# Attention: each head's probabilities turned by two smaller transposes in different row halves of the array

## The chip, the cores and the metric

The kernel runs on one core of a Trainium2 chip. The metric is the device time of one execution in microseconds (us), from the first to the last instruction of the program and what lies around it. The engines that matter here are TensorE (PE, with its weight loads shown apart as PEld), VectorE (DVE), ScalarE (ACT), GpSimd (POOL) and SyncE (SP), which issues DMAs.

## The reference, cut to what matters

A two-layer network: a long-convolution mixer, a mixture of experts, a second mixer, then attention and a second mixture of experts, all f32, over 16 batches of 128 tokens with 256 features. The change touches only the attention of the second layer:

```python
NHEADS = 32; KVHEADS = 8; HEAD_DIM = 64                 # S = 128 tokens in a batch
h = _rms(x, ln_w)
q, k, v = ...                                           # h @ wq, h @ wk, h @ wv, heads apart
q, k = _rope(q, k)
scores = jnp.einsum('bqhd,bkhd->bhqk', q, k) / np.float32(np.sqrt(HEAD_DIM))
causal = jnp.tril(jnp.ones((S, S), bool))
scores = jnp.where(causal[None, None], scores, jnp.float32(-1e+30))
attn = jax.nn.softmax(scores, -1)
o = jnp.einsum('bhqk,bkhd->bqhd', attn, v).reshape(B, S, NHEADS * HEAD_DIM)
x = x + o @ wo
```

The mask is causal: a query among the first 64 tokens gives probability zero to every key among the last 64. So of the 128x128 probabilities of a head one quarter (queries 0 to 63, keys 64 to 127) is zero.

## The kernel before, in words

Everything is written out by hand: each engine has its own program, and semaphores alone hold them together. The attention goes over the 16 batches, and a batch over four steps `i` = 0 to 3, each of which handles eight of the 32 heads (two key heads, told apart as `par` 0 and 1, with four query heads `q` each). The function `body(b)` of each engine says in what order a step's pieces stand there, and `steps` runs it over the batches, with those in the middle as a loop. So there are 64 steps, and the pieces of neighbouring steps and batches are interleaved.

On PE a step is: `score` (L1181) multiplies roped queries and keys, with eight heads in two row halves of the array because a head has 64 features; `pv` (L1203) multiplies values with the turned probabilities of the step before, in two column halves of the array; `proj` (L1163, L1169) projects the next batch to queries, keys and values; `w_o` (L1214), in two of the four steps, is the output projection of a batch before; and at the end `p_t` (L1191) turns the probabilities of the step before. Small pieces (L1145, turned features; L1221, gate logits) stand in some of the steps. An ordinary f32 product is shown as two instructions in the profile, a transpose as one.

A transpose takes the probabilities of a head, `SM` (128 queries on the partitions, 128 keys along the row), as its weights, streams a piece of the identity matrix, and leaves keys on the partitions and queries along the row in PSUM. `p_t` before makes eight transposes of 128x128: the four of `par` 0 into PSUM bank 4, then the four of `par` 1 into bank 5. ACT copies bank 4 to `PT[0]` (L863), DVE bank 5 to `PT[1]` (L1641); `pv` waits for both copies (`ta_taken`, `td_taken`).

The probabilities come about so: DVE masks the scores and takes their maxima (`masked`, L1634), ACT takes the exponentials with their sums (`exps`, L852), DVE inverts the sums (`inverse`, L1646), POOL multiplies (`normalized`, L721) and raises `p_ready`. DVE also does the rope products (L1622, L1624), SP swaps their halves by DMA (L468), and POOL adds them (L713, L714). ACT and DVE do their work strictly in the order of `body`.

L1078, which the prediction uses for a comparison, is a small transpose with weights of a single column elsewhere in the program.

Of the kernel before, what the change touches and what calls it, by code (L numbers as in the profile page):

```python
# [65 lines left out]
def program(nc, x, ctx, conv_k, skip, gate_t, gu, dn, sgu, sdn, dvec, lnw, fflnw,  # L66
            wq, wk, wv, wo, wg, w1, w3, w2, cos, sin, out):
    es = ExitStack()
    with es:
# [3 lines left out]
        def sem(name):  # L73
            return es.enter_context(nc.semaphore(name))
# [149 lines left out]
        o += 2048  # L224
        PT = [carve(SCR, o + 512 * par, 4, P) for par in range(2)]; o += 1024
        OT = carve(SCR, o, 16, P); o += 16 * P
# [36 lines left out]
        dve_seq = sem("dve_seq")  # L263
        dve_settled, pool_settled = sem("dve_settled"), sem("pool_settled")
        st_done, ve_ready, rstd_ready = sem("stats_done"), sem("variance_ready"), sem("rstd_ready")
# [499 lines left out]
        def _(act):  # L765
# [95 lines left out]
            def p_t(b, i):  # L861
                act.wait_ge(ta_full, turned(b, i + 1))
                a.copy(PT[0], PS[:, 4, :].rearrange("p (r q) -> p r q", r=4)).then_inc(ta_taken, 1)  # L863

# [54 lines left out]
        def _(pe):  # L919
# [265 lines left out]

            def p_t(b, i):
                for par in range(2):
                    pe.wait_ge(p_ready, b * 8 + (2 * i - 1 + par))
                    need(pe, td_taken if par else ta_taken, turned(b, i))
                    for q in range(4):  # L1190
                        ins = tr(PS[:, 4 + par, q * P:(q + 1) * P], SM[(i - 1) % 2][par][:, q, :], ident[:])  # L1191
                    ins.then_inc(td_full if par else ta_full, 1)

            def pv(b, i):
# [6 lines left out]
                for par in range(2):  # L1201
                    kv = 2 * ((i - 2) % 4) + par
                    ins = mm(PS[par * HD:(par + 1) * HD, 6, :], Vs[:, kv * HD:(kv + 1) * HD],  # L1203
                             PT[par].rearrange("p r q -> p (r q)"), start=True, stop=True)
                ins.then_inc(pv_full, 1)
# [34 lines left out]
            def body(b):  # L1240
                for i in range(4):
# [3 lines left out]
                    if isinstance(b, int) and b == 0 and i == 0:  # L1245
                        pe.wait_ge(x_done, 16)
                    if there(b):
                        score(b, i)
# [35 lines left out]
        def _(dve):  # L1284
# [354 lines left out]
            def p_t(b, i):  # L1639
                dve.wait_ge(td_full, turned(b, i + 1))  # L1640
                v.tensor_copy(PT[1], PS[:, 5, :].rearrange("p (r q) -> p r q", r=4)).then_inc(td_taken, 1)  # L1641

# [32 lines left out]
            mix(1, lambda: None)  # L1675
            dve.wait_ge(consts, CONSTS + 2)

# [80 lines left out]
```

## Time and profile before

| what | us |
|---|---|
| three runs | 1339.6, 1349.35, 1343.15 |
| their median | 1343.15 |
| the profiled execution's own time | 1346.67 |
| its span, first to last instruction | 1345.1 |
| attention stage in it | about 533 to 1045 |

The profile is one execution. Its times count from the span's start. PE in a row is the stream of matmul instructions, PEld their weight loads, which run beside them where the array allows it. Ends of PE instructions are modelled and overlap their successors, so a pace is read from starts: a row that merges several instructions gives the first start, the time from there to the last end, and their number. The shape behind an instruction (128*128, 64*128, 128*64) is the rows and columns of the array that it uses. Idle time stands in brackets at the end of a row, with the instruction that ended it.

### The profile page before, as it was taken

What the parts mean: (1) busy time and instruction counts of PE and PEld (TensorE: products, weight loads), DVE (VectorE), ACT (ScalarE), POOL (GpSimd) and SP (SyncE); (2) the same over time, 40 slices, a digit from 0 to 9 for tenths busy, and PEclk for the clock granted to TensorE, in tenths of its full rate; (3) what the DMA queues carried; (4) which work ended last, traced back from release to release, by engine and by line L of the source; (5) the groups of instructions that cost most, each with busy time, mean ns of one, the idle gap of its engine ahead of it and who ended that gap; (6) DMA issues with size and microseconds to landing.
All of it is one profiled execution on the core that took longest, in us unless ns stands there. A gap on an engine that the chain in (4) does not pass through costs nothing.

```text
span 1345.1 us, 26620 instructions
## 1 busy us (share of the span) xinstructions
PE 1172.8 (87%) x6112; PEld 788.8 (59%) x6113; DVE 802.3 (60%) x2724; ACT 477.6 (36%) x1701; POOL 693.3 (52%) x615
## 2 busy tenths in 40 slices
PE   4998898699949977999999999999988369999992
PEld 2444555466624446777777777777765235555551
DVE  5998544234468984567777777777775213333332
ACT  3000221233310002655555556655555023333331
POOL 5773324155555724546666666666654315454441
PEclk9999789799969977999999999999998679999996
DMA  8447014466693304112222222222224335555557
GB/s 273 109 139 232 34 65 122 108 100 97 97 301 117 117 1 122 44 44 60 68 68 60 60 60 64 64 60 63 62 64 149 85 62 88 86 87 87 90 87 213
DMA packets 115846, 131.37 MB, mean 98 GB/s; under 512 B 14176, under 2 KB 101344, under 8 KB 115552
## 3 DMA queue, kind: packets, MB, share of 16 engines
q1 hardware_dynamic: 93152, 100.60, 26.0%
q0 software_dynamic: 21216, 28.93, 13.2%
q10 hardware_dynamic: 1440, 1.40, 0.5%
q8 instruction: 16, 0.26, 0.1%
q14 instruction: 22, 0.18, 0.0%
HBM read 65.75 MB, written 48.34 MB: 85 GB/s over the span
## 4 chain that ended last, share of the span: by engine, by line
PE 81%; DMA 5%; issue 5%; DVE 4%; SPq 2%; POOL 1%; ACT 1%; POOLq 0%; DVEq 0%; ACTq 0%
PE PS L1099 15%; PE PS L1169 11%; PE PS L966 8%; PE PS L1214 8%; PE PS L1135 7%; PE PS L1181 5%; PE PS L1203 5%; PE PS L1191 4%; PE PS L965 4%; PE PS L1066 3%; PE PS L1163 2%; PE PS L1091 2%; PE PS L1108 2%; PE PS L1054 2%; DMA SCR<-stream 1%
## 5 line engine op out<-in xcount | busy, mean ns | idle before, releaser
L684 POOL DMA_INDIRECT stream<-SCR,row_tokens x114 | 177.1, 1553 | 215.0 <-ACT SCR L839 202.7
L1099 PE MATMUL PS<-WREG,SCR 128*128 x472 | 211.8, 572 | 8.6 <-ACT SCR L816 4.5
L852 ACT ACTIVATE SCR<-SCR 128x128 f32<-128x128 f32 x512 | 198.1, 389 | 14.6 <-DVE SCR L1634 14.6
L721 POOL TENSOR_TENSOR SCR<-SCR 128x512 f32<-128x512 f32 x128 | 133.8, 1064 | 94.9 <-DVE SCR L1646 94.6
L1169 PEld LDWEIGHTS PS<-SCR,WREG 128*128 128x128 f32 x1280 | 155.1, 197 | 37.2 <-issue 30.9
L1169 PE MATMUL PS<-SCR,WREG 128*128 128x128 f32 x1280 | 164.6, 284 | 3.8 <-DVE SCR L1624 2.8
L667 POOL DMA_INDIRECT rows_by_expert<-SCR,POS x96 | 95.2, 992 | 126.1 <-DVE POS L1454 92.1
L1577 DVE COPY SCR<-PS 128x256 f32<-128x256 f32 (+1 forms) x116 | 49.1, 423 | 176.8 <-PE PS L1108 176.8
L1099 PEld LDWEIGHTS PS<-WREG,SCR 128*128 128x128 f32 x472 | 82.3, 194 | 83.4 <-issue 66.9
L1214 PE MATMUL PS<-WOR,SCR 128*128 128x256 f32 x512 | 117.5, 383 | 0.0
L1135 PE MATMUL PS<-WREG,SCR 128*128 (+1 forms) x456 | 117.3, 380 | 0.0
L1634 DVE CUSTOM_DVE_ANT_0 SCR<-PS,SCR 128x128 f32<-128x128 f32 x512 | 112.2, 282 | 8.5 <-PE PS L1181 8.0
L1214 PEld LDWEIGHTS PS<-WOR,SCR 128*128 128x128 f32 x512 | 95.8, 192 | 14.6 <-issue 2.7
L821 ACT ACTIVATE SCR<-PS 128x256 f32<-128x256 f32 (+1 forms) x118 | 42.4, 359 | 162.2 <-PE PS L1099 162.2
L1622 DVE TENSOR_TENSOR SCR<-PS,SCR 128x512 f32<-128x512 f32 x80 | 55.2, 690 | 73.6 <-PE PS L1169 47.3
L852 ACT ACTIVATION_READ_ACCUMULATOR SCR<-SCR 128x1 f32 x512 | 96.3, 188 | 0.0
L1390 DVE TENSOR_TENSOR WOR<-PS,SCR 128x1024 f32<-128x1024 f32 x64 | 77.7, 1220 | 16.7 <-PE PS L966 14.6
L1203 PE MATMUL PS<-SCR 128*64 128x512 f32 x256 | 70.4, 626 | 17.1 <-ACT SCR L863 9.8
L714 POOL TENSOR_TENSOR SCR<-SCR 128x512 f32<-128x512 f32 x64 | 81.4, 1272 | 0.0
L1135 PEld LDWEIGHTS PS<-WREG,SCR 128*128 128x128 f32 (+1 forms) x456 | 77.6, 190 | 6.0
L1641 DVE COPY SCR<-PS 128x512 f32<-128x512 f32 x64 | 43.9, 686 | 59.0 <-PE PS L1191 58.8
L647 POOL TENSOR_TENSOR SCR<-SCR 128x1024 f32 (+1 forms) x32 | 62.6, 1976 | 30.0 <-PE PS L966 27.6
(178 smaller groups left out, 1982.4 us busy)
## 6 DMA issues: line engine op xcount, KB each, us to landing
SCR<-SCR SPq DMA_DIRECT2D x320, 64.0 KB, 2.0
SCR<-rows_by_expert SPq DMA_DIRECT2D x120, 136.5 KB, 2.1
WREG<-in_w SPq DMA_DIRECT2D x32, 256.0 KB, 3.0
WREG<-in_gu SPq DMA_DIRECT2D x16, 352.0 KB
stream<-zrow SPq DMA_DIRECT2D x2, 2176.0 KB, 12.2
WOR<-toeplitz SPq DMA_DIRECT2D x32, 128.0 KB, 2.1
X<-stream SPq DMA_DIRECT2D x8, 512.0 KB, 7.2
SCR<-stream SPq DMA_DIRECT2D x8, 512.0 KB, 8.1
```

The costliest lines, as they stand in the source:

```text
L667: g.indirect_dma_start(out=xs[n][:, :], out_offset=bass.IndirectOffsetOnAxis(ap=pos[:, j, k:k + 1], axis=0), in_=rows[:, j, :], in_offset= ...
L684: g.indirect_dma_start(out=acc[n][u][:, :], out_offset=bass.IndirectOffsetOnAxis(ap=ids[u][:], axis=0), in_=yt[u], in_offset=None, compute ...
L714: g.tensor_tensor(qT[:, 4 * (n - 1):4 * n, :].rearrange("p r q -> p (r q)"), At[n % 2], Bs[n % 2], ALU.add).then_inc(rp_ready, 1)
L721: g.tensor_tensor(s, s, rinv[i % 2][:, par, :].unsqueeze(2).to_broadcast([P, 4, P]), ALU.mult)\
L852: ins = a.activation(s, s, ACT.Exp, bias=nbias[i % 2][:, par, q:q + 1], scale=-1.0, accum_out=rs[i % 2][:, par, q:q + 1])
L966: ins = mm(bank, TZ[u][:, 0:P], kv[u % 2][blk][:, c], start=(blk == 0), stop=True)
L1099: ins = mm(PS[:, 2 + u, 0:2 * inter], xTt[u][:, k, :], up[:, k, ds(e, 1), :].rearrange("p e j -> p (e j)"), start=(k == 0), stop=(k == 1))
L1135: ins = mm(PS[:, 6 + u, 0:D], aTt[u][0:kr, k, :], down[:, k, ds(e[u], 1), :].rearrange("p e j -> p (e j)"), start=(k == 0), stop=(k == 1))
L1169: ins = mm(bank[:, j * P:(j + 1) * P], w[:, k, j * P:(j + 1) * P], hT[:, k, :], start=(k == 0), stop=(k == 1))
L1203: ins = mm(PS[par * HD:(par + 1) * HD, 6, :], Vs[:, kv * HD:(kv + 1) * HD], PT[par].rearrange("p r q -> p (r q)"), start=True, stop=True)
L1214: ins = mm(PS[:, 2, 0:D], OT[:, t, :], WO[:, t, :], start=(t == 0), stop=(t == 15))
L1634: ins = v.tensor_tensor_reduce(SM[i % 2][par][:, q, :], PS[:, par, q * P:(q + 1) * P], maskneg, -(HD ** -0.5), 3e38, ALU.add, ALU.min, nbi ...
```

## The change

On PE, `p_t` turns a head in two instructions. The first, `hi`, takes the last 64 queries with all 128 keys: weights of 64 rows and 128 columns in the array's rows 64 to 127, and 64 streamed columns into bank 5. The second, `lo`, takes the first 64 queries with the first 64 keys: weights of 64 rows and 64 columns in the array's rows 0 to 63, and 64 streamed columns into partitions 0 to 63 of bank 4. The two alternate through the eight heads. All waits now stand ahead of the first of them, and both banks are reported full by the last two. `PT` is one tile: ACT copies bank 4 (64 partitions) into the first 64 queries of all eight heads, DVE bank 5 into the last 64 queries. The quarter that the mask empties is zeroed once by DVE ahead of the stage, and PE waits for that before the first scores. `pv` reads the same values from the same layout as before, by heads.

```diff
-        PT = [carve(SCR, o + 512 * par, 4, P) for par in range(2)]; o += 1024
+        PT = carve(SCR, o, 2, 4, P); o += 1024
...
             def p_t(b, i):
                 act.wait_ge(ta_full, turned(b, i + 1))
-                a.copy(PT[0], PS[:, 4, :].rearrange("p (r q) -> p r q", r=4)).then_inc(ta_taken, 1)
+                a.copy(PT[0:64, :, :, 0:64], PS[0:64, 4, :].rearrange("p (a r q) -> p a r q", a=2, r=4))\
+                    .then_inc(ta_taken, 1)
...
             def p_t(b, i):
+                need(pe, ta_taken, turned(b, i))
+                need(pe, td_taken, turned(b, i))
+                pe.wait_ge(p_ready, b * 8 + 2 * i)
+                settle(pe, pe_settled)
                 for par in range(2):
-                    pe.wait_ge(p_ready, b * 8 + (2 * i - 1 + par))
-                    need(pe, td_taken if par else ta_taken, turned(b, i))
                     for q in range(4):
-                        ins = tr(PS[:, 4 + par, q * P:(q + 1) * P], SM[(i - 1) % 2][par][:, q, :], ident[:])
-                    ins.then_inc(td_full if par else ta_full, 1)
+                        c = slice((4 * par + q) * 64, (4 * par + q + 1) * 64)
+                        s = SM[(i - 1) % 2][par]
+                        hi = tr(PS[:, 5, c], s[64:P, q, :], ident[64:P, 64:P])
+                        lo = tr(PS[0:64, 4, c], s[0:64, q, 0:64], ident[0:64, 0:64])
+                lo.then_inc(ta_full, 1)
+                hi.then_inc(td_full, 1)
...
                     ins = mm(PS[par * HD:(par + 1) * HD, 6, :], Vs[:, kv * HD:(kv + 1) * HD],
-                             PT[par].rearrange("p r q -> p (r q)"), start=True, stop=True)
+                             PT[:, par].rearrange("p r q -> p (r q)"), start=True, stop=True)
...
                         pe.wait_ge(x_done, 16)
+                        pe.wait_ge(consts, CONSTS + 3)
...
             def p_t(b, i):
                 dve.wait_ge(td_full, turned(b, i + 1))
-                v.tensor_copy(PT[1], PS[:, 5, :].rearrange("p (r q) -> p r q", r=4)).then_inc(td_taken, 1)
+                v.tensor_copy(PT[:, :, :, 64:P], PS[:, 5, :].rearrange("p (a r q) -> p a r q", a=2, r=4))\
+                    .then_inc(td_taken, 1)
...
-            dve.wait_ge(consts, CONSTS + 2)
+
+            v.memset(PT[64:P, :, :, 0:64], 0.0).then_inc(consts, 1)
+            dve.wait_ge(consts, CONSTS + 3)
```

PE's order in the second step of a batch, before, from the projection over the output projection and the transposes to the next scores (PS is PSUM; WREG, WOR and SCR are regions of SBUF that hold weights and work tiles; a transpose names what it streams, `ident`, first):

```order
L1169 MATMUL PS<-SCR,WREG 128x128 [waits rope_taken]
L1169 MATMUL PS<-SCR,WREG 128x128 x7
L1214 MATMUL PS<-WOR,SCR 128x256 [waits o_taken,rope_taken,wo_in]
L1214 MATMUL PS<-WOR,SCR 128x256 x7
L1191 MATMUL PS<-ident,SCR 128x128 [waits turned_taken_by_act,p_normalized]
L1191 MATMUL PS<-ident,SCR 128x128 x3
L1191 MATMUL PS<-ident,SCR 128x128 [waits turned_taken_by_dve,p_normalized]
L1191 MATMUL PS<-ident,SCR 128x128 x3
L1181 MATMUL PS<-SCR 128x128 [waits s_masked,roped]
L1181 MATMUL PS<-SCR 128x128 x7
L1203 MATMUL PS<-SCR 64x512 [waits v_moved,o_taken,turned_taken_by_dve,turned_taken_by_act]
L1203 MATMUL PS<-SCR 64x512
```

The same place in the changed kernel, where L1196 is `hi`, L1197 `lo`, and the size is that of the output:

```order
L1170 MATMUL PS<-SCR,WREG 128x128 [waits rope_taken]
L1170 MATMUL PS<-SCR,WREG 128x128 x7
L1221 MATMUL PS<-WOR,SCR 128x256 [waits o_taken,rope_taken,wo_in]
L1221 MATMUL PS<-WOR,SCR 128x256 x7
L1196 MATMUL PS<-ident,SCR 128x64 [waits p_normalized,turned_taken_by_act,turned_taken_by_dve]
L1197 MATMUL PS<-ident,SCR 64x64
...
L1182 MATMUL PS<-SCR 128x128 [waits s_masked,roped]
L1182 MATMUL PS<-SCR 128x128 x7
L1210 MATMUL PS<-SCR 64x512 [waits v_moved,o_taken,turned_taken_by_dve,turned_taken_by_act]
L1210 MATMUL PS<-SCR 64x512
```

The eight transposes in two groups, each behind its own waits, have become 16 (the pair of rows stands eight times there), which alternate between two sizes behind one set of waits; the output projection ahead of them and the scores behind them stand where they stood.

DVE's order ahead of the stage, before, from the last roots of the layer norm to the first rope products:

```order
L1327 TENSOR_TENSOR lnv<-lnv 128x12 [waits dve_seq]
L1328 TENSOR_SCALAR lnv<-lnv 128x12 [waits dve_seq]
L1622 TENSOR_TENSOR SCR<-PS,SCR 128x512 [waits proj_full,consts_made]
L1624 TENSOR_TENSOR SCR<-PS,SCR 128x512
L1622 TENSOR_TENSOR SCR<-PS,SCR 128x512 [waits proj_full]
```

The same place in the changed kernel:

```order
L1335 TENSOR_TENSOR lnv<-lnv 128x12 [waits dve_seq]
L1336 TENSOR_SCALAR lnv<-lnv 128x12 [waits dve_seq]
L1686 MEMSET SCR 64x8x64
L1630 TENSOR_TENSOR SCR<-PS,SCR 128x512 [waits proj_full,consts_made]
L1632 TENSOR_TENSOR SCR<-PS,SCR 128x512
L1630 TENSOR_TENSOR SCR<-PS,SCR 128x512 [waits proj_full]
```

One instruction, the zeroing of 64 partitions of `PT`, has come ahead of the first rope product; nothing else on DVE has moved.

## Rows read from the trace of the kernel before

**Rows 1.** The page's part 1: busy time, share, instructions of each engine.

```profile
PE 1172.8 (87%) x6112; PEld 788.8 (59%) x6113; DVE 802.3 (60%) x2724; ACT 477.6 (36%) x1701; POOL 693.3 (52%) x615
```

**Rows 2.** The page's part 4: the chain that ended last, by engine and line.

```profile
PE 81%; DMA 5%; issue 5%; DVE 4%; SPq 2%; POOL 1%; ACT 1%; POOLq 0%; DVEq 0%; ACTq 0%
PE PS L1099 15%; PE PS L1169 11%; PE PS L966 8%; PE PS L1214 8%; PE PS L1135 7%; PE PS L1181 5%; PE PS L1203 5%; PE PS L1191 4%; PE PS L965 4%; PE PS L1066 3%; PE PS L1163 2%; PE PS L1091 2%; PE PS L1108 2%; PE PS L1054 2%; DMA SCR<-stream 1%
```

**Rows 3.** Attention stage: its length, busy PE, PEld, DVE, ACT, POOL (instructions), clock, DMA, GB/s.

```profile
533.00:1045.00 512.00, 490.15 (x3639) 385.30 (x3639) 369.18 (x1629) 297.24 (x1232) 306.91 (x332) 0.98 0.23 66
```

**Rows 4.** PE's timeline, one batch: start us, length us, line, shape, count.

```profile
607.27 1.04 PE L1191 MATMUL PS<-ident,SCR 128*128 128x128 f32 x8
608.24 1.16 PE L1181 MATMUL PS<-SCR 64*128 64x128 f32 x16
...
613.94 1.04 PE L1191 MATMUL PS<-ident,SCR 128*128 128x128 f32 x8
614.91 1.16 PE L1181 MATMUL PS<-SCR 64*128 64x128 f32 x16
616.00 0.44 PE L1145 MATMUL PS<-ident,SCR 128*128 128x128 f32 x2
616.37 1.08 PE L1203 MATMUL PS<-SCR 128*64 128x512 f32 x4
617.38 2.05 PE L1169 MATMUL PS<-SCR,WREG 128*128 128x128 f32 x16
619.27 0.38 PE L1145 MATMUL PS<-ident,SCR 128*128 128x128 f32 x2
619.49 1.95 PE L1169 MATMUL PS<-SCR,WREG 128*128 128x128 f32 x16
...
621.64 1.07 PE L1191 MATMUL PS<-ident,SCR 128*128 128x128 f32 x8
...
624.42 1.08 PE L1203 MATMUL PS<-SCR 128*64 128x512 f32 x4 [0.62 <-ACT SCR L863]
```

**Rows 5.** L1191 by source line: ns min/median/max, first and last start us.

```profile
L1191 PEld LDWEIGHTS PS<-ident,SCR x512: 138/141/370, 533.6 to 1038.7; 128*128 128x128 f32 x171
L1191 PE MATMUL PS<-ident,SCR x512: 272/273/454, 533.8 to 1038.9; 128*128 128x128 f32 x171
```

**Rows 6.** L1078 by source line, weights of one column.

```profile
L1078 PEld LDWEIGHTS PS<-ident,SCR x4: 79/80/84, 222.9 to 1068.1; 128*1 128x1 f32 x4
L1078 PE MATMUL PS<-ident,SCR x4: 272/322/417, 222.9 to 1068.2; 128*1 128x128 f32 x4
```

**Rows 7.** PE's timeline around 223.05 us, L1078.

```profile
222.94 0.38 PE L1078 MATMUL PS<-ident,SCR 128*1 128x128 f32 x2
```

**Rows 8.** Timelines of ACT and DVE, same batch: the copies and the rope.

```profile
607.91 0.59 ACT L863 COPY SCR<-PS 128x512 f32<-128x512 f32 x1 [2.50 <-PE PS L1191]
...
623.17 0.58 ACT L863 COPY SCR<-PS 128x512 f32<-128x512 f32 x1
...
608.35 0.69 DVE L1641 COPY SCR<-PS 128x512 f32<-128x512 f32 x1 [2.94 <-PE PS L1191]
...
621.24 0.69 DVE L1622 TENSOR_TENSOR SCR<-PS,SCR 128x512 f32<-128x512 f32 x1 [0.41 <-POOL SCR L714]
...
623.64 0.68 DVE L1641 COPY SCR<-PS 128x512 f32<-128x512 f32 x1
```

**Rows 9.** POOL's timeline, same batch.

```profile
616.84 2.03 POOL L721 TENSOR_TENSOR SCR<-SCR 128x512 f32<-128x512 f32 x2
619.52 0.46 POOL L713 TENSOR_TENSOR SCR<-SCR 128x128 f32<-128x128 f32 x1 [0.66 <-DMA SCR<-SCR]
619.93 1.27 POOL L714 TENSOR_TENSOR SCR<-SCR 128x512 f32<-128x512 f32 x1
```

**Rows 10.** PE's waits in the stage: us in total, times, longest us.

```profile
PE PS L1203 <- ACT SCR L863: 9.8, 13, 2.7
PE PS L1203 <- issue: 7.3, 4, 2.4
```

More of the change, by code:

```diff
@@ L263, in program @@
         dve_seq = sem("dve_seq")
-        dve_settled, pool_settled = sem("dve_settled"), sem("pool_settled")
+        dve_settled, pool_settled, pe_settled = sem("dve_settled"), sem("pool_settled"), sem("pe_settled")
         st_done, ve_ready, rstd_ready = sem("stats_done"), sem("variance_ready"), sem("rstd_ready")
```

## The prediction

> **What bounds the kernel now.** I read the page's busy shares first, then the chain of waits, then the attention stage alone, because the diff touches nothing else. PE is busy 87% of the span [rows 1], and the chain that ended last is PE for 81% of it, with the lines of the attention stage among its shares: L1169, the projections, 11%, L1214, the output projection, 8%, L1181, the scores, and L1203, the product of probabilities and values, 5% each, and L1191, the transposes that the diff replaces, 4% [rows 2]. In the stage (533 to 1045 us) PE is busy 490 of 512 us, DVE 369, ACT 297, POOL 307, at granted clock 0.98 [rows 3]. So a step of this stage costs what PE spends on it, except where PE itself waits: ahead of L1203, 9.8 + 7.3 = 17.1 us in all [rows 10].
>
> PE's timeline shows where its time goes inside one batch, four steps long [rows 4]. Three prices are read from it.
> - **Pace of a transpose.** Eight L1191 last 1.04 us from the first start to the last end, one lasts 0.273 [rows 5]; (1.04 - 0.273) / 7 = 0.11 us from start to start. Two L1078, whose weights are a single column, last 0.38 us together and 0.272 one [rows 6, 7]: the same 0.11. So the pace is that of the 128 streamed columns, not of the weights; 64 columns should stream in about 0.055 (estimate, half).
> - **Change of the array's shape.** From the first transpose (607.27, 613.94) to the first score (608.24, 614.91) it is 0.97 us, 0.09 to 0.10 more than 8 x 0.11. The transposes use the array as 128x128, the scores as 64x128. L1145 beside a change takes 0.37 for its two (616.00 to 616.37), without one 0.22 (619.27 to 619.49). Every change of shape in these rows has such a gap; I use 0.095.
> - **First weight load after a change.** Nothing covers it. The 0.15 that L1145 pays is 0.095 and 0.055 for a transpose's load of 128 columns; the records agree, 0.141 for 128 columns and 0.080 for one [rows 5, 6]. For ordinary f32 weights it is 0.10 (L1169's 16 last 2.05 us from 617.38 after a change, 1.95 from 619.49 without one).
>
> **The change, part by part.** Removed: 8 transposes of 128 columns in each of 64 steps. Added: 16 in each, alternately a 64x128 one in rows 64 to 127 (64 columns streamed, 128 of weights) and a 64x64 one in rows 0 to 63 (64 and 64).
>
> *What the forecast takes.* The streamed columns stay the same in sum (16 x 64 against 8 x 128), so a gain is possible only if the two row halves run at the same time. The scores show that two equal shapes in different row halves do: 16 instructions of 128 columns take 1.09 us (614.91 to 616.00) with one change and one uncovered load in it [rows 4], which leaves (1.09 - 0.095 - 0.10) / 16 = 0.056 each, half of 0.11. But the two new instructions do not have equal shapes, one is 128 columns wide and the other 64. In the rows of before a change of width alone, from L1203's 128x64 to L1169's 128x128, already costs (the 0.10 above). No row has two shapes in rows that do not meet. Nearest are the changes that the trace does show, all of which pay, so I take the gap at each of them:
> - changes: one into the first, 15 between the 16, one out to the scores, 17 x 0.095 = 1.62
> - uncovered loads: 8 x (0.055 + 0.03) = 0.68 (0.03 is half, by the columns)
> - streams: 16 x 0.055 = 0.88
>
> That is 3.18 us where 0.97 stands now: +2.2 per step, 64 x 2.2 = +141 us. From it comes back most of what PE waits ahead of L1203 now (17.1 us), since PE is later there: I take 14. Sum: +127.
>
> The Trainium skill, "TensorEngine Tiling", Key Properties, says that changing the tiling mode, and not just the tile, drains the engine; it lists 64x128 and 64x64 as two modes. By that rule the sum stands as it is.
>
> *Bounds of it.* Below, the loads hide although the shape changes: 2.5 us, +1.53 per step, 98 - 17 = +81. Above, the loads take what ordinary f32 weights take (0.10 and 0.05), +0.52 per step, and no wait comes back: 141 + 33 = +174. The first bound for an unpriced gap between separate row halves is below both: no gap at all, which is the first rival.
>
> *Costed at nothing, with the cover.* Both waits for normalized probabilities now stand ahead of the first transpose: POOL ended that work 2.4 us or more earlier in the steady steps (618.87, by a row of 616.84 + 2.03, against 621.64) [rows 4, 9]. ACT's copy can begin only after the last transpose, 0.44 us later than now; it ends at 608.50 and DVE's at 609.04 [rows 8], so DVE's is the last one either way, and both copies still move 512 elements per partition (0.59 and 0.69). Without that cover PE would wait up to 0.1 us per step, 6 us. PE's sequencer gets two more waits and one increment per step; the rows don't price them, they lie between nothing and one gap of 0.1 us (6 us), and I take nothing because PE shows no idle time in these steps. The zeroing of one quarter of PT on DVE is one instruction at the stage's start; the nearest row is a whole copy, 0.69 us, once. PE's wait for it stands where PE waits for the first roped rows anyway. Nothing moves on SP's or POOL's queue.
>
> **The rivals.**
>
> *1. The row halves overlap: faster.* Mechanism: shapes that share no rows don't hinder each other, so the pair goes at the slower of load (0.055) and stream (0.055). It decides at one place, the step from a 64x128 tile to a 64x64 one in the other row half: below about 0.02 us per change (0.25 to 0.39 over 15) the kernel wins. Price: a change and a load to get in (0.15) and 8 pairs of 0.06 are 0.63 us; the gap to the scores stays (0.095) or goes, together with half of the scores' uncovered load. Against 0.97 that is 0.25 to 0.39 less per step. But not in four steps of four. In the last step of a batch PE already waits for DVE: the row says ACT (0.62 us at 624.42), but ACT's copy ended at 623.75 and DVE's at 624.32 [rows 4, 8]. DVE was late because its rope instruction at 621.24 waited for POOL's L714, and POOL at 619.52 for the DMA of the swapped halves [rows 8, 9], which starts from the projection that ended at 613.94. What the transposes at 613.94 and 621.64 save is waited for at 624.42. Two steps of four count: 32 x 0.25 to 0.39 = 8 to 12 us, at most 25 if all 64 did. Time 1337. For it: the scores' pairs. Against it: every change of shape in the rows pays. The Trainium skill, "TensorE: Matmul & The Clock Gate", Part 3, says that a weight load overlaps with a running matmul when its row group differs; by that rule this rival would come.
>
> *2. No gaps, no gain.* The instructions follow each other without a gap but one at a time, or the change does not do what it says because something else paces a pair: 0.11 per head as now. The change of shape only moves from behind the transposes to ahead of them: 0 to 0.1 us per step, 1347 to 1353. The Trainium skill, same page, LDWEIGHTS, puts a load at its column count over 1.2 GHz, whatever the rows, so 0.107 for 128 columns; then eight pairs take 0.86 even side by side, and rival 1 becomes this one. The 0.055 of [rows 4] disagrees with it for transposes, and the measurement decides.
>
> *3. Gaps, and the clock falls too.* The granted clock of the stage is 0.98 [rows 3], nearly all at 2.4 GHz. With gaps PE would stream only 0.88 of 3.18 us in these stretches. If the level fell to 1.2 GHz over the stretch, loads and streams (1.56 us) would take twice as long, and if the next 2 us of projection ran so too, 3.5 us more: 64 x 1.56 to 3.5 = 100 to 220 us on top, 1575 to 1695.
>
> **The numbers.** The sum is made against the profiled execution, 1346.67 us (span 1345.1); the median of the runs shown is 1343.15, 3.5 us or 0.3% below it. 1346.67 + 127 = 1474; against the median 1470, which I forecast. Chances: gaps at every change 0.47, the same with a fallen clock 0.06, overlap 0.31, no gaps and no gain 0.16. The likeliest case's own range is 1424 to 1521. The range for all must take in the overlap (1333 against the median, 1328 with a little more of it), so it goes from 1328 to 1520: about 0.06 lies above for the clock, 0.04 for the upper bound, and 0.06 below for an overlap that gains in every step. What a measurement of this kernel can tell from no change is about 1%, 13 us. Faster by more than that is a third of the overlap's chance: 0.10. Within 1%: the rest of it and nearly all of rival 2, 0.36. Slower: 0.54.
>
> **What would show it.** In the profile after, the time from the first transpose of a step to its first score is 3.2 us if the forecast holds, 0.6 to 0.75 for rival 1, near 1.0 for rival 2. Starts of neighbouring transposes in different row halves lie 0.15 to 0.2 us apart in the forecast, a few ns in rival 1. PE's wait ahead of L1203 (its line in the changed kernel) in the last step goes to zero in the forecast and grows from 0.6 to about 1 us in rival 1. The copies' 0.59 and 0.69 stay. The granted clock of the stage at 0.98 excludes rival 3. The prediction is wrong from its first term if a change between tiles of separate row halves costs nothing; and if the gap is there but nearer 0.05, the time falls to about 1420.

## The result and the profile after

The changed kernel takes **1330.28 us** (median of four runs, 1326.59 to 1332.51), the kernel before 1344.73 us in four runs. The medians lie 14.4 us or 1.1% apart; the ratio of the runs is 0.988, with an interval of 0.986 to 0.991, so the kernel is faster. The forecast was 1470 us, so it was wrong in direction. The first rival, that the row halves overlap, came true and gave a little more than its price.

Part 1 and part 4 of the page after (busy time of each engine; the chain that ended last, by engine), as in [rows 1, 2], then the attention stage's window as in [rows 3], with its shorter end (length, busy PE, PEld, DVE, ACT, POOL with their instructions, granted clock, DMA share, GB/s):

```profile
PE 1151.5 (87%) x6624; PEld 767.5 (58%) x6625; DVE 806.0 (61%) x2725; ACT 476.9 (36%) x1701; POOL 693.3 (52%) x615
PE 70%; issue 8%; DVE 7%; ACT 5%; DMA 5%; SPq 2%; POOL 2%; DVEq 0%; POOLq 0%; ACTq 0%
```
```profile
533.00:1030.00 497.00, 470.78 (x4150) 363.77 (x4149) 371.67 (x1629) 296.91 (x1231) 306.83 (x332) 0.98 0.24 68
```

PE is busy 21 us less than in [rows 1], and its share of the chain fell from 81% to 70%, while issue, DVE and ACT rose: the chain now leaves PE where PE waits for a copy of ACT or DVE. The granted clock of the stage is 0.98 as before, so rival 3 plays no part.

PE's timeline after, three steps. The first group is the second step of a batch (i = 1); the rows from 607.27 in [rows 4] are the third step's (i = 2), whose transposes stand behind an output projection too. The next is the fourth (i = 3), which answers the rows from 613.94. The last is the step that the prediction calls the last of a batch, i = 0 of the next round, in which a batch's last probabilities are turned; it answers the rows from 621.64 (L1196 is `hi`, L1197 `lo`, L1182 the scores, L1210 the product of probabilities and values):

```profile
594.85 0.27 PE L1196 MATMUL PS<-ident,SCR 64*128 64x64 f32 x1
...
595.33 0.33 PE L1182 MATMUL PS<-SCR 64*128 64x128 f32 x1
595.34 0.22 PE L1196 MATMUL PS<-ident,SCR 64*128 64x64 f32 x1
...
596.44 1.08 PE L1210 MATMUL PS<-SCR 128*64 128x512 f32 x4
...
609.63 0.27 PE L1196 MATMUL PS<-ident,SCR 64*128 64x64 f32 x1
...
610.24 1.16 PE L1182 MATMUL PS<-SCR 64*128 64x128 f32 x16
...
617.50 0.27 PE L1196 MATMUL PS<-ident,SCR 64*128 64x64 f32 x1
...
617.74 0.22 PE L1196 MATMUL PS<-ident,SCR 64*128 64x64 f32 x1
617.75 0.22 PE L1197 MATMUL PS<-ident,SCR 64*64 64x64 f32 x1
617.80 0.22 PE L1196 MATMUL PS<-ident,SCR 64*128 64x64 f32 x1
...
620.01 1.08 PE L1210 MATMUL PS<-SCR 128*64 128x512 f32 x4 [0.85 <-ACT SCR L863]
```

A `hi` and the `lo` nearest to it start 0 to 30 ns apart, and pair follows pair at 0.06 us (617.74 to 617.80). The first score starts 0.48 us after the first transpose (594.85 to 595.33), where it was 0.97 (607.27 to 608.24 in [rows 4]); there is no gap to the scores any more. Only in the fourth step is it 0.61 (609.63 to 610.24): the scores come 0.12 us behind the last transpose there, where the loop over the batches closes, and the profile names no wait. The last line of a step tells what becomes of the gain. In the second step L1210 follows at once. In the last step its wait is 0.85 us where it was 0.62. PE's waits in the stage (us in total, times, longest), against 9.8 and 7.3 us in [rows 10]:

```profile
PE PS L1210 <- ACT SCR L863: 16.0, 19, 2.1
PE PS L1210 <- issue: 2.7, 3, 1.8
```

Another 2.0 us of L1210's waits name DVE's copy, so they are 20.7 us in all where they were 17.1.

POOL and DVE in the last step, which answer [rows 8, 9]:

```profile
615.11 0.46 POOL L713 TENSOR_TENSOR SCR<-SCR 128x128 f32<-128x128 f32 x1 [0.46 <-DMA SCR<-SCR]
```
```profile
616.83 0.69 DVE L1630 TENSOR_TENSOR SCR<-PS,SCR 128x512 f32<-128x512 f32 x1 [0.21 <-POOL SCR L714]
...
619.23 0.68 DVE L1649 COPY SCR<-PS 128x512 f32<-128x512 f32 x1
```

The row at 620.01 names ACT, but DVE's copy ended at 619.91, just ahead of it. From DVE's first rope product to L1210 it is 3.18 us in both kernels (616.83 to 620.01; 621.24 to 624.42 in [rows 4, 8]). So this step is paced by DVE, whose ropes wait for POOL, which waits for a DMA; PE can only wait longer there. The fourth step loses its gain by itself: 0.13 us at the scores, as shown, and the rest at L1210, which waits 0.18 us where it followed at once. Behind it the turned features (L1146) come 2.03 us after the start of the projection ahead of them, where it was 1.89 (617.38 to 619.27 in [rows 4]):

```profile
611.95 1.08 PE L1210 MATMUL PS<-SCR 128*64 128x512 f32 x4 [0.18 <-ACT SCR L863]
612.96 2.05 PE L1170 MATMUL PS<-SCR,WREG 128*128 128x128 f32 x16
614.99 0.44 PE L1146 MATMUL PS<-ident,SCR 128*128 128x128 f32 x2
```
```profile
580.16 0.48 DVE L1678 SCALAR_TENSOR_TENSOR SCR<-X,rms,SCR 128x256 f32<-128x256 f32 x1
...
611.76 3.17 DVE L1678 SCALAR_TENSOR_TENSOR SCR<-X,rms,SCR 128x256 f32<-128x256 f32 x1
```
```profile
612.62 2.03 POOL L721 TENSOR_TENSOR SCR<-SCR 128x512 f32<-128x512 f32 x2
```

DVE's second row is its work for those features, which ends at 614.93. The same instruction took 0.48 us at 580.16, where it started ahead of POOL's L721 (580.31). In the steady batches, of both kernels, it starts while POOL is at work already (L714 from 611.39, then L721) and ends 0.29 us behind POOL's L721 (614.65 to 614.93). So the late features are set by POOL's products, as far as the rows show. Two steps of four gain, two don't.

**The sum of it.** By the starts of L1203 and L1210 in the two traces a batch in the middle of the stage takes 31.60 us instead of 32.36, 0.76 less. The two free steps give all of that, 2 x 0.38: 0.49 us saved from the first transpose to the first score, less 0.1 for the gap that moved to the entry (310 ns from the last L1221 to the first L1196, 215 from one L1221 to the next). The stage from the first such product to the last shrank by 15 us:

```profile
L1210 PE MATMUL PS<-SCR x256: 592/614/1117, 537.0 to 1025.9; 128*64 128x512 f32 x128
```

This row is of the view by source line (ns min/median/max, first and last start). L1203's of before reads 536.9 to 1041.1. At the steady rate 16 batches would give 16 x 0.76 = 12 us of it. But only 11 of the 15 steps from batch to batch are steady in both traces, 8.4 us; the first and last batches, whose waits are irregular in both, gave the other 7, some 3 us more than at that rate. Outside the stage the profiled executions differ by 2 us, with code that is the same; the runs of a kernel scatter by more than that.

### The profile page after: what moved, and what is told of

Same layout as the page of the kernel before. It is cut to its first block, busy times and chain, and to the rows that moved or that the text cites. A ratio compares the mean times of both kernels' runs of the same rounds, so it can differ in the third digit from the quotient of the medians.

```text
span 1327.9 us, 27598 instructions
## 1 busy us (share of the span) xinstructions
PE 1151.5 (87%) x6624; PEld 767.5 (58%) x6625; DVE 806.0 (61%) x2725; ACT 476.9 (36%) x1701; POOL 693.3 (52%) x615
## 4 chain that ended last, share of the span: by engine, by line
PE 70%; issue 8%; DVE 7%; ACT 5%; DMA 5%; SPq 2%; POOL 2%; DVEq 0%; POOLq 0%; ACTq 0%
PE PS L1100 15%; PE PS L967 8%; PE PS L1221 8%; PE PS L1136 7%; PE PS L1170 7%; PE PS L966 4%; PE PS L1210 4%; ACT SCR L852 3%; PE PS L1182 2%; PE PS L1067 2%; PE PS L1164 2%; PE PS L1092 2%; PE PS L1109 2%; PE PS L1055 2%; DMA SCR<-stream 1%
## 5 line engine op out<-in xcount | busy, mean ns | idle before, releaser
L721 POOL TENSOR_TENSOR SCR<-SCR 128x512 f32<-128x512 f32 x128 | 133.8, 1065 | 87.4 <-DVE SCR L1655 86.6
L1221 PE MATMUL PS<-WOR,SCR 128*128 128x256 f32 x512 | 118.3, 385 | 0.0
L1221 PEld LDWEIGHTS PS<-WOR,SCR 128*128 128x128 f32 x512 | 96.3, 193 | 15.1 <-issue 2.9
L1210 PE MATMUL PS<-SCR 128*64 128x512 f32 x256 | 71.5, 635 | 20.7 <-ACT SCR L863 16.0
L714 POOL TENSOR_TENSOR SCR<-SCR 128x512 f32<-128x512 f32 x64 | 81.5, 1274 | 0.0
L1182 PE MATMUL PS<-SCR 64*128 64x128 f32 x1024 | 76.9, 284 | 0.0
```

Source lines behind the costliest of these rows:

```text
L721: g.tensor_tensor(s, s, rinv[i % 2][:, par, :].unsqueeze(2).to_broadcast([P, 4, P]), ALU.mult)\
L1182: ins = mm(PS[:, par, q * P:(q + 1) * P], qT[rows, 4 * i + q, :], kT[rows, i, :], start=True, stop=True)
L1221: ins = mm(PS[:, 2, 0:D], OT[:, t, :], WO[:, t, :], start=(t == 0), stop=(t == 15))
```

## The experiments

Theory and rivals at the start: (1) tiles in different row halves overlap although one is 128 columns wide and the other 64, so the price that the forecast put on a change of shape doesn't exist here; (2) it exists, but not for this pair, and then the runs must find what brings it out; (3) the gain is not the overlap but the quarter that is left out.

### Both instructions of one shape

```diff
-                        lo = tr(PS[0:64, 4, c], s[0:64, q, 0:64], ident[0:64, 0:64])
+                        lo = tr(PS[:, 4, c], s[0:64, q, :], ident[0:64, 0:64])
```

(and ACT's copy over 128 partitions)

> The second transpose of a pair takes all 128 keys too, so both have the same shape (64x128) and nothing is left out of the turning; ACT copies 128 partitions. Theory one, width is free: a gap comes only where the number of array rows changes. Theory two, sharing decides: no gap between tiles that share no rows, whatever their shapes. Both: the transposes still take 0.48 to 0.50 us from the first to the last start, and the time stays at that of the changed kernel, 1330 within 5 us. If leaving out the masked quarter is what pays (a load of 64 columns instead of 128), the pair slows by about 0.03 us, 0.2 us per step, and some 6 to 10 us come back: 1337 to 1340.

1329.07 us, ratio 0.990 [0.986, 0.993], the changed kernel's time. PE's timeline:

```profile
597.09 0.22 PE L1196 MATMUL PS<-ident,SCR 64*128 64x64 f32 x1
597.09 0.22 PE L1197 MATMUL PS<-ident,SCR 64*128 64x64 f32 x1
597.15 0.22 PE L1196 MATMUL PS<-ident,SCR 64*128 64x64 f32 x1
```

The pace is the same 0.06 us per pair, and a batch takes the same 31.60 us. So the quarter left out is worth nothing that can be measured, and the change of width costs nothing. It does let the lower half run ahead: the eight `lo` follow each other at 0.056 us with 64 columns of weights, at 0.062 with 128, but the upper half needs its 0.49 us either way.

### Both instructions in the same rows

```diff
-                        lo = tr(PS[0:64, 4, c], s[0:64, q, 0:64], ident[0:64, 0:64])
+                        lo = tr(PS[0:64, 4, c], s[64:P, q, 0:64], ident[64:P, 64:P])
```

> The second transpose of a pair takes its weights from rows 64 to 127 as well (so the first 64 queries get wrong values), 64x64 beside 64x128 in the same rows. Theory one (width is free): no gaps, but one after the other, 16 at 0.055 to 0.06, so 0.85 to 0.95 us from first to last start, and the time back near 1345. Theory two (sharing rows with another shape pays): a gap of 0.095 and an uncovered load at each change, about 3 us from first to last start, and about 1460 to 1480.

1339.08 us in one run, beside a median of 1343.99 for the kernel before.

```profile
598.12 0.22 PE L1197 MATMUL PS<-ident,SCR 64*64 64x64 f32 x1
598.17 0.22 PE L1196 MATMUL PS<-ident,SCR 64*128 64x64 f32 x1
598.24 0.22 PE L1197 MATMUL PS<-ident,SCR 64*64 64x64 f32 x1
```

Now each instruction waits for the one before, 0.055 to 0.06 us from start to start, 0.93 us for the 16 (0.49 in the changed kernel). There is no gap at any of the 15 changes of width, even in the same rows. A steady batch takes 32.47 us, no less than the 32.36 of before, so the 5 us between the times do not come from the steps. The overlap of the row halves is the whole gain per step, and separate rows are not what keeps the gap away.

### Other row counts: 32 and 128

The lower instruction takes only 32 of its 64 queries, or it takes all 128:

```diff
+ lo = tr(PS[0:64, 4, (4 * par + q) * 64:(4 * par + q) * 64 + 32], s[0:32, q, 0:64], ident[0:32, 0:32])
```
```diff
+ lo = tr(PS[:, 4, q * P:(q + 1) * P], s[:, q, :], ident[:])
```

> The second transpose of a pair takes only 32 queries, as a 32x64 tile in rows 0 to 31 (the other 32 of the first 64 queries are left out), so the two share no rows but differ in row count, 64 and 32. Theory one: the row count changes 16 times, each with 0.095 us and an uncovered load, about 2.9 us from first to last start, about 1460. Theory two: no gap, 0.48 to 0.50 us, 1330.

> The second transpose of a pair takes the whole array (128x128, all queries and keys, 128 streamed columns, overwriting one another in its bank, so the values are wrong). Row count and shared rows both change 16 times per step: both theories expect the gap that the prediction priced, 0.095 and the uncovered load each time: (0.095 + 0.055 + 0.055) + (0.095 + 0.055 + 0.11) = 0.465 us per pair, 3.6 us from first to last start, some 3.1 us per step more than the changed kernel, 1330 + 190 = 1520. If the gap is not there, 16 streams alone, 8 x 0.165 = 1.3 us and about 1360.

1522.05 and 1545.84 us, one run each. PE's timelines, and the stage's window of the first:

```profile
602.84 0.27 PE L1196 MATMUL PS<-ident,SCR 64*128 64x64 f32 x1
603.04 0.21 PE L1197 MATMUL PS<-ident,SCR 32*64 32x32 f32 x1
603.19 0.27 PE L1196 MATMUL PS<-ident,SCR 64*128 64x64 f32 x1
...
605.75 2.08 PE L1182 MATMUL PS<-SCR 64*128 64x128 f32 x16
```
```profile
596.73 0.28 PE L1196 MATMUL PS<-ident,SCR 64*128 64x64 f32 x1
596.93 0.33 PE L1197 MATMUL PS<-ident,SCR 128*128 128x128 f32 x1
597.20 0.27 PE L1196 MATMUL PS<-ident,SCR 64*128 64x64 f32 x1
```
```profile
533.00:1225.00 692.00, 688.62 (x4146) 491.53 (x4147) 328.14 (x1627) 296.76 (x1223) 308.58 (x332) 0.86 0.17 48
```

Here is the forecast's price, to the size: 0.20 us from `hi` to `lo` is `hi`'s uncovered load of 0.055, its stream of 0.055 and a gap of 0.095. The way back from `lo` to `hi` fits as well, 0.15 with half a load and half a stream in the first run, 0.26 to 0.27 with 128 streamed columns in the second. The two instructions of the first run share no rows and don't overlap: the gap needs no common row. It comes with a change of the tile's row count. The clock fell too, to 0.86 in the stage (rival 3's mechanism): behind the gaps the scores at 605.75 take 2.08 us where they took 1.16 in [rows 4]. With it the time went past what the gaps alone give: 64 x 2.15 us = 138 for 16 instructions in 2.64 us instead of 0.49, where 192 us was measured. The rest, and the miss of the 1460 expected, is put down to the clock; no run has these gaps at the full clock. The second run, expected at 1520, had 0.92 in its stage.

### Both value products in one column half

```diff
-                    ins = mm(PS[par * HD:(par + 1) * HD, 6, :], Vs[:, kv * HD:(kv + 1) * HD],
+                    ins = mm(PS[0:HD, 6, :], Vs[:, kv * HD:(kv + 1) * HD],
```

> Both products of probabilities and values go to columns 0 to 63 of the array (the second overwrites the first, so the values are wrong); everything else is the changed kernel. Theory one, as the last runs left it (the row count of a tile makes the gap, its width does not) cannot say why the step from these 128x64 products to the 128x128 projections has a gap with the same row count. Theory one-a: the column half in use makes it (a tile that starts at column 64), so with columns 0 to 63 alone the gap behind the products goes from 0.095 to nothing, while the one ahead of them (64 rows to 128) stays. Theory one-b: at 128 rows width does count, and both gaps stay. In either case the two products no longer run side by side: about 0.85 us more per step, 64 x 0.85 = 54 us, 1385.

1365.99 us, one run.

```profile
612.02 1.93 PE L1210 MATMUL PS<-SCR 128*64 128x512 f32 x4
613.89 1.98 PE L1164 MATMUL PS<-WREG,SCR 128*128 128x512 f32 x4
```

The four run one after the other, 0.429 us from start to start (median of the single instructions), and from the last to the projection it is 0.522, the same as in the kernel before (616.86 to 617.38, single instructions). So the gap of 0.093 at 128x64 to 128x128 stays when the other column half is idle. Between ordinary products of 128 rows a change of width does cost, as the forecast had read; between the transposes of 64 rows it does not. Two differences were left: the rows, and the kind of instruction. The time grew by 36 us and not by the expected 54: a steady batch takes 34.30 us, 2.70 more, since part of four times 0.85 falls into waits that stood ahead of L1210 anyway (0.36 us instead of 0.9 in the last step).

### The lower instruction as an ordinary product

A transpose is a product with the identity, so the same block can be turned by an ordinary f32 product, with 64 columns or, as control, with 128:

```diff
-                        lo = tr(PS[0:64, 4, c], s[0:64, q, 0:64], ident[0:64, 0:64])
+                        lo = mm(PS[0:64, 4, c], s[0:64, q, 0:64], ident[0:64, 0:64], start=True, stop=True)
```
```diff
+                        lo = mm(PS[:, 4, c], s[0:64, q, :], ident[0:64, 0:64], start=True, stop=True)
```

> The change with the lower rows' 64x64 instruction as an ordinary float32 product by the identity (the same weights, the same 64 columns of identity) instead of a transpose; the values it delivers are the same 64x64 block turned. Theory A (a gap belongs to a change of the 64- or 128-wide tile between ordinary products, and a narrow float32 transpose is run by the array as a full-width one): every change between the two instructions of a pair now takes the 0.095 us gap and a load that nothing covers, as the tile of 32 rows did: 200 or so ns from hi to lo, 2.5 to 3 us for the 16, 1450 to 1540 us in all. Theory B (in half the rows a change of width costs nothing for products and transposes alike; the gap at the two value products belongs to their 128 rows): pairs still start together, 0.5 us for the 16, 1325 to 1335 us. Theory C (going from a transpose to a product costs something itself): a gap here and also in the full-width control.

> Control of the run before: the lower rows' instruction as an ordinary float32 product too, but with all 128 keys as weights (64x128), so that both instructions of a pair have tiles of one shape; ACT's copy takes 128 partitions. Theories A and B: no gap, 0.5 us for the 16, 1325 to 1335 us. Theory C: a gap between transpose and product although the shape is the same, 1 us or more for the 16, above 1340 us.

1616.77 and 1388.47 us, one run each. Timelines of both (an ordinary product is two instructions):

```profile
601.12 0.27 PE L1196 MATMUL PS<-ident,SCR 64*128 64x64 f32 x1
601.32 0.33 PE L1197 MATMUL PS<-ident,SCR 64*64 64x64 f32 x2
601.58 0.27 PE L1196 MATMUL PS<-ident,SCR 64*128 64x64 f32 x1
```
```profile
595.34 0.27 PE L1197 MATMUL PS<-ident,SCR 64*128 64x64 f32 x1
595.35 0.22 PE L1196 MATMUL PS<-ident,SCR 64*128 64x64 f32 x1
595.45 0.27 PE L1197 MATMUL PS<-ident,SCR 64*128 64x64 f32 x1
```

The weight loads of the products by source line, of both runs:

```profile
L1197 PEld LDWEIGHTS PS<-ident,SCR x1024: 129/132/228, 530.2 to 1313.1; 64*64 64x64 f32 x171
L1197 PEld LDWEIGHTS PS<-ident,SCR x1024: 182/188/331, 534.6 to 1083.9; 64*128 64x128 f32 x171
```

With 64 columns the gap is there: 0.20 us from `hi` to `lo`, between tiles of 64 rows, in different halves, of the same widths as in the changed kernel. With 128 columns `hi` starts 10 ns behind a `lo`, so going from a transpose to a product costs nothing and theory C falls by its mechanism. Its numbers came true all the same (1.73 us for the 24 instructions, above 1340 us), for another reason, which A and B had missed: each of the 16 product instructions takes 0.11 us in its rows, twice a transpose of the same 64 streamed columns. The weight loads fit that. A load's record is 0.188 us for a product's 128 columns, 0.132 for 64, 0.141 for a transpose's 128 [rows 5] and 0.080 for one column [rows 6]; less the 0.08, the columns themselves take about 0.11, 0.05 and 0.06 (estimates). So a load of 128 columns outlasts the stream of 0.055 and sets the pace. With 64 columns it doesn't: there the second instruction of a product follows the first, whose load nothing covers, at 0.107, and `hi` follows the second at 0.149, a stream and a gap. The first run passed the top of its range, 3.51 us for the 24, because of this second instruction, and its 1616.77 us because the granted clock of its stage fell to 0.82 besides.

So theory A holds as measured: a tile of 64 columns beside one of 128 brings the gap as an ordinary product, with 64 rows here and with 128 in the run before; as a float32 transpose it doesn't. That the array runs a narrow transpose as a full-width tile is the reading that fits; what the array does inside was not seen. The Trainium skill, "TensorEngine Tiling", Key Properties (a change of mode drains the engine) agrees with the 0.20 us of the runs with 32 rows, 128 rows and the narrow product; the two modes that the prediction took from there for `hi` and `lo` showed no gap as transposes, and the measurement decides. The same page of the Trainium skill, under Restrictions, has column tiling exclude transpose mode for FP32 input, and that agrees with the pair that shows no gap: a transpose of 64 columns would then not be another mode.

### All upper ones first, then all lower ones

```diff
                 for par in range(2):
                     for q in range(4):
...
                         hi = tr(PS[:, 5, c], s[64:P, q, :], ident[64:P, 64:P])
+                for par in range(2):
+                    for q in range(4):
...
                         lo = tr(PS[0:64, 4, c], s[0:64, q, 0:64], ident[0:64, 0:64])
```

> The change with the eight upper-row transposes first and the eight lower-row ones behind them, instead of in turn. If the gain is the overlap of neighbours in different row halves and the engine starts an instruction only once the one before it has started, the overlap is left at the one seam between the groups: 0.85 to 0.95 us for the 16 (the same-rows run took 0.93), 1335 to 1342 us. If the engine can look ahead over several instructions to a free row half, the lower group starts early: nearer 0.5 us and 1330.

1335.88 us, one run, beside 1345.50 for before. PE's timeline (L1201 is `lo`):

```profile
595.03 0.52 PE L1196 MATMUL PS<-ident,SCR 64*128 64x64 f32 x5
595.33 0.24 PE L1201 MATMUL PS<-ident,SCR 64*64 64x64 f32 x1
595.39 0.22 PE L1196 MATMUL PS<-ident,SCR 64*128 64x64 f32 x1
```

Neither expectation on the 16, which take 0.72 us from the first start to the last, though the time lies at the edge of the first one's. The first lower one starts while three upper ones that stand ahead of it in the program have not started, so the engine looks some instructions ahead to a free row half, but not far enough to overlap all eight. Taking turns is worth the remaining 0.24 us per step.

### The new transposes in two steps of four

The second and third step of a batch turn the new way and the others the old, then the reverse (the condition and the old code stand in `p_t` of PE, ACT and DVE):

```diff
+                if i not in (1, 2):      # the second run: (3, 0)
+                    ...                  # eight transposes of 128x128, copies by bank, as before
+                    return
```

> The new transposes stand only in the two steps of a batch whose products PE does not wait for (i = 1 and 2), the old ones in the two others (i = 3 and 0). Theory: what the other two save is waited for again at the product of the batch's last step, so this alone gives nearly all of the gain in the steady batches, 2 x 0.37 = 0.74 us per batch: 1331 to 1334, ratio 0.990 to 0.993. Rival: each step's saving counts, half of the 14.4 us: 1337, ratio 0.9945.

> The other way about: new transposes only in the steps i = 3 and 0. Theory: their saving is absorbed by the wait for DVE's copy, whose lateness comes from the rope and its DMA, so nearly no gain, at most the 2 to 4 us of the first and last batches: 1340 to 1344, ratio 0.997 to 1.0; and PE's wait ahead of the product in the last step grows by about 0.3 to 0.7 us. Rival: half of the gain, 1337, ratio 0.9945.

1326.99 us, ratio 0.990 [0.988, 0.993], and 1339.63 us, 0.997 [0.995, 0.999]. PE's waits in the stage of the second (its L1221 is the product of probabilities and values):

```profile
PE PS L1221 <- ACT SCR L866: 15.0, 13, 2.4
PE PS L1221 <- issue: 4.8, 5, 2.3
```

Two steps carry the gain of the whole change, and the batch takes 31.6 us as with all four. In the other two the batch stays at 32.35 and the wait ahead of the product grows instead, in the last step of a steady batch from 0.62 to 1.03 us; the 3.7 us of that run do not come from the steady batches. That what the last two steps save is waited for again, as the prediction read from [rows 8, 9], is shown.

### DVE's and ACT's order in the last step

If DVE's ropes hold the last step back, its copy of the turned probabilities can go ahead of the second rope, and ACT's copy ahead of its last two exponentials. First on the changed kernel, then on the kernel before:

```diff
+                    if i == 0 and there(prev):
+                        p_t(b, i)
                     if there(b + 1):
                         rope(b + 1, i + 1)
...
-                    if there(prev):
+                    if i and there(prev):
                         p_t(b, i)
```

(on DVE; `rope(b + 1, i + 1)` is the second of this step. On ACT `p_t` is called in `exps` after six of the eight.)

> The changed kernel, and in the last step of a batch (i = 0) the two copies of the turned probabilities stand earlier in their queues: on DVE between the two rope products instead of behind them, on ACT behind six of the eight exponentials instead of behind all. Theory: the wait ahead of the product there (0.85 us in the steady batches) goes, and the second rope, 0.7 us later, then makes PE wait 0.1 to 0.2 us for a projection's bank: 0.6 to 0.8 us per batch, 10 to 12 us, 1318 to 1321 and ratio 0.980 to 0.983. Rival: DVE or POOL is what bounds a batch's length now, and the wait moves to the next product or projection: 1330, ratio 0.989.

> The kernel before with the same two moves as in the reordered change (in the last step VectorE's copy of the turned probabilities goes between its two ropes, ScalarE's copy behind six of its eight exponentials). It separates the move from the transposes. If the two gains add, it takes about 13 us less than the kernel before, as the reordered change does against the change: ratio 0.988 to 0.992. If the move only uncovers what the shorter transposes had gained and lost again in the last step (0.34 us of 32 per batch, 5 to 6 us), it takes 6 to 9 us less: 0.993 to 0.996. If the move needs the shorter transposes, no difference: 0.999 to 1.001.

**1316.41 us** (1313.94 to 1320.28), ratio 0.981 [0.979, 0.983], and 1330.24 us, 0.988 [0.985, 0.990]. The last step of the kernel before with the new order, PE and DVE:

```profile
619.79 1.16 PE L1183 MATMUL PS<-SCR 64*128 64x128 f32 x16
620.88 1.08 PE L1205 MATMUL PS<-SCR 128*64 128x512 f32 x4
```
```profile
619.90 0.69 DVE L1643 COPY SCR<-PS 128x512 f32<-128x512 f32 x1 [0.22 <-PE PS L1193]
```

DVE now copies as soon as the transposes are there, and the wait of 0.62 us in [rows 4] is gone: the batch takes 31.67 us, 0.69 less than before. On the changed kernel it takes 30.71, 0.89 less and more than the 0.6 to 0.8 expected, since there the order also frees 0.2 us that the shorter transposes had lost in this step. So the two changes are separate and nearly add up: 15 us for the order alone (16 x 0.69 = 11 of it in the steady batches), 14 for the transposes alone, 27 for both (1343.32 to 1316.41). Of the second expectation's cases the first holds, at its edge. The version with both beats both kernels.

## Why the prediction was wrong

- **The step that failed** is the term "changes: one into the first, 15 between the 16, one out to the scores, 17 x 0.095 = 1.62", and with it the uncovered loads of 0.68 and the streams taken one after another. Measured: the gap into the first is there (0.095); the 15 between and the one out to the scores are 0; the loads are hidden but for the first (0.11 us from the first `hi` to the second, 0.06 from there on), and the halves overlap. 0.48 us stands where 3.18 was forecast.
- **Why it failed.** Each gap in [rows 4] is a change of row count, or one of width at 128 rows with an ordinary product of 64 columns on one side of it. The new pair changes neither the row count nor, as a transpose, the width that counts. The prediction lumped all of them as "change of shape", took "all of which pay" from rows of other kinds, and wrote itself that no row had the case. One row came near it and did not pay. The transposes L1078, of which the prediction took the pace alone, stand right behind products of 128 columns in the trace of before:

```profile
221.65 1.45 PE L1066 MATMUL PS<-SCR,WREG 128*128 128x512 f32 x3
222.94 0.38 PE L1078 MATMUL PS<-ident,SCR 128*1 128x128 f32 x2
```

From 221.65 to 222.94 it is 1.29 us for three instructions of 512 streamed columns, 0.43 each, their own pace: no gap from 128 columns to a transpose of one. The runs with 32 rows, 128 rows and an ordinary product show that the price was right where there is one: 0.20 us at the change, 2.6 to 3.5 us per step, with a fallen clock 1522 to 1617 us. That forecast's kernel exists, but it is another one.
- **Rival 1** had the mechanism right and that two steps of four count. Of the other two, the last is paid for at its wait, which grew to 0.85 where rival 1 said about 1; what the fourth saves is lost in its own step, at the scores and its L1210, and not at the last step's wait as rival 1 had it. Its 0.6 to 0.75 us to the first score were 0.48. Its sum, 8 to 12 us, meets the 12 us of the steady rate at the upper end, because the gap to the scores went with their uncovered load; the 2 us by which the medians go beyond it are no more than what the irregular batches at the stage's ends gave. It had the lower chance, 0.31 against 0.47.
- **What held:** the copies' times (0.58 and 0.69 us); normalized probabilities and the added waits, which show no wait in the steady steps (the 0.1 us at the entry is the gap); the clock at 0.98. Rival 2 falls with the same-rows run, which shows what no overlap gives: a batch as long as before. The rule of the Trainium skill that it cites, a load of 107 ns for 128 columns, does not hold for these transposes: pairs with 128 columns of weights in both follow each other at 0.06 us. The ordinary products, with 0.11 us per instruction, fit it.
- **The range** held the time only at its lowest edge, and the chance of faster by over 1%, 0.10, was too low: rival 1's upper end, 12 us, already lay next to that mark of 13.

## What to carry to other kernels

Before pricing a reconfiguration gap, sort the gaps that the trace shows by what changes (row count, column count, kind of instruction), look in the whole trace, not only in the stage, for changes without a gap, and don't charge a case that none of them is. Small float32 transposes in different row halves, in turn, run two at a time. Then look for the step where another engine sets the pace: what PE saves there is waited for, and here moving two copies ahead in their engines' order gave as much as the transposes did.

## What the hardware showed unexpectedly

- TensorE starts instructions out of program order when their row halves differ: in the rows of after, a score starts at 595.33 ahead of the last `hi` at 595.34, which the program has first; in the grouped run a `lo` starts ahead of three `hi`. The Trainium skill, "TensorE: Matmul & The Clock Gate", Part 3, has matmuls start and end in program order; these rows differ, and the measurement decides. The changed kernel reports each bank full by the last instruction of its own half.
- Behind a load of 128 columns an ordinary f32 product of 64 streamed columns takes 0.11 us per instruction in its rows, a transpose of as many 0.06. The load's record is 0.188 us for the one and 0.141 for the other.
- A DVE instruction that takes 0.48 us where it starts ahead of POOL's products (L1678, L1669 before) lasts 3.0 to 3.1 us in the steady batches of both kernels, where POOL is at work already, and ends 0.29 us behind POOL's L721 each time. No run here varies either side alone.
- Where gaps fill the turning of the probabilities, the granted clock of the stage falls from 0.98 to 0.92, 0.86 and 0.82 (128 rows, 32 rows, narrow product), between its two levels of 1.2 and 2.4 GHz on average, although PE is shown as busy nearly all the time (688.62 of 692 us with 32 rows).
